# Joined square roots and expert choice for two graphs at a time in a graph layer with routed experts

## What was changed

The three Newton roots of a step (row variance of one graph, degrees of another, second variance of a third) become one root on 16 columns, `root`, with one guess, `guess`, at the start of ScalarE's step. The scaling by zero degrees is one instruction; the negated copy of the degrees goes, and the neighbours' weights are negated instead. Graphs 0 to 13 are taken in pairs for `choose`, `place` and `share` (8 row tiles at once, every second step), and graphs 14 and 15 each alone; scaling the logits stays for each graph. The ring of output rows goes from 3 to 4. The second normalising subtracts the mean and multiplies; the added 1 moves to the two halves' instructions. The weights' rests are made in 16 pieces inside the weave of the emptying steps, and the bias parts move from step 5 to step 18. The core of the diff:

```diff
-    PAYS = 3
+    PAYS = 4
+    GROUPS = [(g, g + 1) for g in range(0, B - 2, 2)] + [(B - 2,), (B - 1,)]
...
+            def guess(r):
+                if r.a:
+                    act.wait_ge(var_ready, r.a.n + 1)
+                if r.b:
+                    act.wait_ge(degc_ready, r.b.n + 1)
+                if r.c:
+                    act.wait_ge(var2_ready, r.c.n + 1)
+                act.activation(r.buf[:, 2, r.cols], r.buf[:, 0, r.cols], ACT.Ln).then_inc(logs_made, 1)
+                act.wait_ge(logs_made, r.no)
+                act.activation(r.buf[:, 1, r.cols], r.buf[:, 2, r.cols], ACT.Exp, scale=-0.5).then_inc(guess_ready, 1)
...
+            def root(r):
+                dve.wait_ge(guess_ready, r.no)
+                s = Steps(dve, root_steps, r.no - 1, 3)
+                weave(newton(s, *[r.buf[:, k, r.cols] for k in (0, 1, 2, 2, 3)]))
                 s.close()
-                dve.tensor_scalar(s_neg[g.par][:], s_deg[g.par][:, 1, :], -1.0, None, ALU.mult).then_inc(sdeg_ready, 1)
+                if r.b:
+                    g = r.b
+                    after(dve, v_ready, 2 * (g.n - 1))
+                    dve.scalar_tensor_tensor(out=s_deg[g.par][:].rearrange("p k t -> p (k t)"),
+                                             in0=deg[g.par][:].rearrange("p k t -> p (k t)"), scalar=0.0,
+                                             in1=r.buf[:, 3, T:3 * T], op0=ALU.not_equal, op1=ALU.mult).then_inc(sdeg_ready, 1)
...
# VectorE, one step
-            def graphs(g0, g1, g2, g3, g4, g5, g6):
-                weave(g5 and second_norm(g5), g6 and place(g6), g6 and share(g6))
+            def graphs(i, g0, g1, g2, g3, g4, g5, g6):
+                c5, c6, alone = group_done(g5), group_done(g6), i > B + 1
+                if g6 and alone:
+                    split(g6)
+                weave(g5 and second_norm(g5), c6 and place(c6), c6 and share(c6))
                 if g4:
                     combine(g4)
-                if g6:
+                if g6 and not alone:
                     split(g6)
-                weave(g5 and second_root(g5), g3 and scale_rows(g3))
+                if 0 < i < B + 5:
+                    root(Root(i, g1, g3, g5))
                 if g4:
                     outer(g4)
-                weave(g5 and choose(g5), in_turn(g1 and normalise(g1), g5 and second_normalise(g5), g0 and statistics(g0)))
+                if g5:
+                    scale_logits(g5)
+                weave(c5 and choose(c5),
+                      in_turn(g1 and normalise(g1), g5 and second_normalise(g5), g0 and statistics(g0),
+                              i >= B and rest_of_weights(*RESTS[i - B])),
+                      i == B + 2 and parts_of_bias())
                 if g4:
                     first_sum(g4)
                 if g2:
                     degrees(g2)
...
# ScalarE, one step
+                if i > 0:
+                    guess(Root(i, g1, g3, g5))
                 if g2:
                     evacuate(g2, 2)
...
-                if g2:
-                    degree_guess(g2)
...
                 if g4:
                     x1_out(g4)
-                    second_guess(g4)
-                if g0:
-                    first_guess(g0)
```

More of the change, by code:

```diff
@@ L34, in gnn_moe_kernel @@
     RING, HEAD = 12, 8
-    PAYS = 3
+    PAYS = 4
+    GROUPS = [(g, g + 1) for g in range(0, B - 2, 2)] + [(B - 2,), (B - 1,)]
+    GMAX = max(len(members) for members in GROUPS)
     assert N == T * P == 512 and D == P and E == 8 and B % 2 == 0 and HC == 2
@@ L116, in gnn_moe_kernel @@
         mv = pair_of("mv", [P, T, 2])
-        rs = pair_of("rs", [P, 4, T])
-        rstd = pair_of("rstd", [P, T])
+        roots = pair_of("roots", [P, 4, 4 * T])
         u_rows = pair_of("u_rows", [P, T, D])
@@ L129, in gnn_moe_kernel @@
         xo = pair_of("xo", [P, T * D])
-        pay = [sb(f"pay{i}", [P, T, ROW]) for i in range(PAYS)]
+        pay_all = sb("pay_all", [P, PAYS, T, ROW])
+        pay = [pay_all[:, i] for i in range(PAYS)]
         st2 = pair_of("st2", [P, T, 6])
         mv2 = pair_of("mv2", [P, T, 2])
-        rs2 = pair_of("rs2", [P, 4, T])
-        norm2 = pair_of("norm2", [P, 2, T])
         x2 = pair_of("x2", [P, T, D])
         x1_t = pair_of("x1_t", [P, T * P])
[L137 to L148, removed]
+        lo8 = pair_of("lo8", [P, GMAX * T, E])
+        eq8 = pair_of("eq8", [P, GMAX * T, E])
+        ky8 = pair_of("ky8", [P, GMAX * T, E])
+        l28 = pair_of("l28", [P, GMAX * T, E])
+        m4 = pair_of("m4", [P, 6, GMAX * T])
+        gap2 = pair_of("gap2", [P, 2, GMAX * T])
+        e8 = pair_of("e8", [P, 2, GMAX * T])
+        w4 = pair_of("w4", [P, 3, GMAX * T])
+        pick = pair_of("pick", [P, GMAX * T, NPAIR], BF16)
+        picked = pair_of("picked", [P, GMAX * T, NPAIR])
+        slot_f = pair_of("slot_f", [P, GMAX * T])
+        slot_all = sb("slot_all", [P, PAYS, T], I32)
         base_all = sb("base_all", [P, NPAIR])
@@ L239, in __init__, with group_of, group_done, root_of_rows @@
                 self.ring, self.lap = n % PAYS, n // PAYS
+        class Group:
+            def __init__(self, no):
+                self.no, self.par, self.first = no, no % 2, GROUPS[no][0]
+                self.graphs = [Item(n) for n in GROUPS[no]]
+                self.rows = len(self.graphs) * T
+                self.rings = slice(self.first % PAYS, self.first % PAYS + len(self.graphs))
+        def group_of(g):
+            return next(Group(no) for no, members in enumerate(GROUPS) if g.n in members)
+        def group_done(g):
+            return group_of(g) if g and g.n == GROUPS[group_of(g).no][-1] else None
+        class Root:
+            def __init__(self, no, a, b, c):
+                self.no, self.a, self.b, self.c = no, a, b, c
+                self.buf = roots[no % 2]
+                self.cols = slice(0 if a else T if b else 3 * T, 4 * T if c else 3 * T if b else T)
+        def root_of_rows(g):
+            return roots[(g.n + 1) % 2]
+        def root_of_degrees(g):
+            return roots[(g.n + 3) % 2]
+        def root_of_sums(g):
+            return roots[(g.n + 5) % 2]
         def pipeline(count, stages, step, between=None):
@@ L247, in pipeline @@
             for i in range(count + stages - 1):
-                step(*[at(i - j) for j in range(stages)])
+                step(i, *[at(i - j) for j in range(stages)])
                 if between:
@@ L287, in each, with per_tile @@
         def each(ap, n):
-            return ap.unsqueeze(2).broadcast_to([P, T, n])
-        def per_tile(ap, n):
-            return ap.unsqueeze(1).broadcast_to([P, T, n])
+            return ap.unsqueeze(2).broadcast_to([P, ap.shape[1], n])
+        def per_tile(ap, rows, n):
+            return ap.unsqueeze(1).broadcast_to([P, rows, n])
         def adj_loads(g):
             return g.turn + g.par
+        RESTS = [(0, 3), (3, 7), (7, 11), (11, 16), (16, 16), (16, 16)]
         U = 4
         ACT_PARTS = 3
-        POOL_BLANK, POOL_ALL = 5, 23
-        DVE_SHIFT, DVE_FOLD, DVE_PEAK, DVE_SCALE, DVE_ALL = 5, 7, 8, 22, 26
+        POOL_BLANK, POOL_ALL = 5, 25
+        DVE_SHIFT, DVE_FOLD, DVE_PEAK, DVE_SCALE, DVE_ALL = 6, 8, 9, 15, 31
         class Tile:
@@ L533, in evacuate @@
                                accum_out=deg[g.par][:, 1, t:t + 1]).then_inc(adj_t_ready, 1)
[L535 to L538, removed]
             def u_out(g):
@@ L578, in lead_x @@
                 act.wait_ge(x2_ready, g.n + 1)
-                act.activation(parts_of(pay[g.ring][:])[:, :, 0:D], x2[g.par][:], ACT.Copy).then_inc(lead_ready, 1)
+                act.activation(parts_of(pay[g.ring])[:, :, 0:D], x2[g.par][:], ACT.Identity, bias=1.0).then_inc(lead_ready, 1)
             def x1_out(g):
@@ L584, in x1_out, with gate_exp @@
                 act.activation(x1_t[g.par][:], bank_x[:], ACT.Copy).then_inc(x1_t_ready, 1)
[L586 to L589, removed]
+            def gate_exp(c):
+                act.wait_ge(gap_ready, c.no + 1)
+                after(act, pay_ready, c.no - 1)
+                act.activation(e8[c.par][:, :, 0:c.rows], gap2[c.par][:, :, 0:c.rows], ACT.Exp).then_inc(e_ready, 1)
             def lead_of_weights(part):
@@ L596, in lead_of_weights, with graphs @@
                 act.activation(w_all[:, es, 2 * layer, :], whole, ACT.Copy, scale=scale_f[:, layer:layer + 1]).then_inc(act_c, 1)
-            def graphs(g0, g1, g2, g3, g4, g5):
+            def graphs(i, g0, g1, g2, g3, g4, g5):
+                c5, alone = group_done(g5), i > B
+                if i > 0:
+                    guess(Root(i, g1, g3, g5))
                 if g2:
@@ L610, in graphs @@
                     sum_rows(g1)
-                if g5:
-                    gate_exp(g5)
+                if g5 and alone:
+                    lead_x(g5)
+                if c5:
+                    gate_exp(c5)
                 if g2:
@@ L616, in graphs @@
                     evacuate(g1, 0)
-                if g2:
-                    degree_guess(g2)
```

(120 more changed lines are left out.)

150 lines of the change are left out of this document (67 added, 83 removed).

## The program it belongs to

```python
x = x + gnn(layernorm(x), adj)
x = x + ffn(layernorm(x))

# gnn
xn = (x - mu) * rsqrt(var + 1e-5) * gamma + beta
s_out, s_in = rsqrt(adj.sum(1)), rsqrt(adj.sum(2))      # 0 where the sum is 0
L = eye - s_out[:, :, None] * adj * s_in[:, None, :]
return softplus(xn @ W_self + einsum('bij,bjf->bif', L, xn) @ W_neigh)

# ffn
logits = x @ Wg + bg + bias
topk_vals, topk_idx = top_k(logits, 2);  w = softmax(topk_vals)
y_e = relu(x @ W1[e] + b1[e]) @ W2[e] + b2[e]
return sum over the two chosen e of w_e * y_e
```

## Where the time went without the edit

| | |
|---|---|
| time, median of 3 | 436.06 us (434.52 to 436.93) |
| profiled execution | 437.23 us, span 435.5 us |
| VectorE (DVE) busy | 378.6 us, 87% |
| TensorE (PE) busy | 346.3 us, 80% |
| ScalarE (ACT) busy | 319.3 us, 73% |
| GpSimd (POOL) busy | 168.7 us, 39% |
| mean granted TensorE clock | 0.903 |

### Its profile

The page is one execution under the profiler, slowest core; times in us unless marked ns, Lnnn a source line. Parts: engine busy times, 40 slices in busy tenths (PEclk is TensorE's granted clock), DMA queues, the critical chain, the costliest instruction groups (busy, mean ns, idle before and its releaser), DMA issues.

```text
span 435.5 us, 13704 instructions
## 1 busy us (share of the span) xinstructions
PE 346.3 (80%) x3981; PEld 313.9 (72%) x3981; DVE 378.6 (87%) x1691; ACT 319.3 (73%) x826; POOL 168.7 (39%) x299
## 2 busy tenths in 40 slices
PE   2699878888878887788653249999989999999980
PEld 1566868787768887787652149988888988888870
DVE  2739999999999999999989738989989999999980
ACT  5558758879998898886521048998889998899950
POOL 8000003333322233333224503555545555555551
PEclk9799897989999989988885559999999999999995
DMA  7964424554444556522101253555654334333200
GB/s 228 340 186 144 133 77 132 194 191 151 164 160 133 178 196 194 195 75 63 38 25 61 86 144 106 158 175 161 186 171 110 105 110 117 98 84 87 55 2 0
DMA packets 51501, 56.77 MB, mean 130 GB/s; under 512 B 6492, under 2 KB 39670, under 8 KB 51457
## 3 DMA queue, kind: packets, MB, share of 16 engines
q1 hardware_dynamic: 44434, 43.40, 33.8%
q0 software_dynamic: 6016, 12.74, 8.3%
q10 hardware_dynamic: 1008, 0.14, 0.2%
HBM read 39.67 MB, written 18.41 MB: 133 GB/s over the span
## 4 chain that ended last, share of the span: by engine, by line
DVE 35%; PE 30%; issue 13%; SPq 9%; ACT 4%; DMA 4%; DVEq 1%; POOL 1%; ACTq 1%; POOLq 0%
PE bank_z L1071 6%; DVE pre L733 4%; PE bank_a L1206 3%; PE bank_a L1208 3%; PE bank_a L1207 3%; DVE x L783 3%; DVE st L758 3%; SPq L394 2%; SPq L395 2%; DVE u_rows L703 2%; SPq L391 2%; DVE pay L838 2%; DVE st L684 2%; SPq L384 2%; PE bank_p L1216 2%
## 5 line engine op out<-in xcount | busy, mean ns | idle before, releaser
L492 POOL DMA_INDIRECT out_dram<-yo,rows_in x92 | 90.7, 985 | 87.0 <-DVE yo L1003 62.8
L476 POOL DMA_INDIRECT sorted_rows<-pay,slot x64 | 64.1, 1002 | 128.1 <-DVE pay L838 113.5
L1071 PE MATMUL bank_z<-sv,adj_t 128*128 128x128 f32 x512 | 77.3, 316 | 26.7 <-ACT sv L558 26.7
L1071 PEld LDWEIGHTS bank_z<-sv,adj_t 128*128 128x128 f32 x512 | 73.1, 228 | 29.9 <-ACT sv L558 29.9
L648 ACT ACTIVATE w_two<-w_all 128x768 f16 x92 | 77.7, 845 | 0.5 <-issue 0.2
L990 DVE SCALAR_TENSOR_TENSOR hl<-bank_a,hh 128x512 f16<-128x512 f32 x92 | 63.4, 690 | 15.2 <-ACT hh L643 10.7
L1206 PE MATMUL bank_a<-xt,w_two 128*128 128x128 f16 x368 | 67.9, 222 | 1.6 <-ACT w_two L648 1.6
L1207 PE MATMUL bank_a<-xt,w_two 128*128 128x128 f16 x368 | 67.9, 222 | 0.0
L1208 PE MATMUL bank_a<-xt,w_two 128*128 128x128 f16 x368 | 67.8, 222 | 0.0
L643 ACT ACTIVATE hh<-bank_a 128x512 f16<-128x512 f32 x92 | 54.9, 597 | 17.3 <-PE bank_a L1208 14.6
L1042 PE MATMUL bank_a<-ident,adj_s 128*128 128x128 f32 x256 | 42.8, 293 | 7.7 <-DMA adj_s<-in_adj_dram 7.6
(11 more groups left out here) (225 smaller groups left out, 1045.0 us busy)
## 6 DMA issues: line engine op xcount, KB each, us to landing
adj_s<-in_adj_dram SPq DMA_DIRECT2D x15, 1024.0 KB, 6.1
rows_in<-sorted_rows SPq DMA_DIRECT2D x92, 130.0 KB, 2.2
x_s<-in_x_dram SPq DMA_DIRECT2D x16, 256.0 KB, 5.1
xr_s<-in_x_dram SPq DMA_DIRECT2D x16, 256.0 KB, 6.7
sorted_rows<-blank_rows SPq DMA_DIRECT2D x29, 130.0 KB
out_dram<-yo,rows_in POOLq DMA_INDIRECT x92
adj_s<-in_adj_dram SPq DMA_DIRECT2D x4, 256.0 KB, 5.6
w1f<-in_L_ffn_W_dram SPq DMA_DIRECT2D x1, 1024.0 KB, 9.0
```

What stands on the lines that cost most here:

```text
L476: pool.indirect_dma_start(sorted_rows[:, :], bass.IndirectOffsetOnAxis(ap=slot[g.ring][:, t:t + 1], axis=0), pay[g.ring][:, t, :], None).t ...
L492: pool.indirect_dma_start(out_rows, bass.IndirectOffsetOnAxis(ap=rows_in[:, n % RING, TOKEN:TOKEN + 1].bitcast(I32), axis=0), yo[n % U][:] ...
L1071: last_mm = pe.matmul(bank_z[:, r * P:(r + 1) * P], adj_t[g.par][:, t, r * P:(r + 1) * P], sv[g.par][:, t, :], start=(t == 0 and r == 0), ...
```

## Forecast, written ahead of the run

The prediction took VectorE to bound the graph stage: 10 us saved in eleven full steps, about 4 in emptying and about 2 in filling, 16 us in sum, so 420 us, between 411 and 429.

## On the chip

Faster: a run takes 3.6% less time than it did.

The changed kernel took 420.07 us (median of 4, 419.79 to 420.56) against 436.11 us for the kernel before, measured with it (median of 4, 434.52 to 436.93): a ratio of 0.9638, 95% interval 0.9609 to 0.9667, 16.0 us less. The profiled execution took 419.96 us (span 418.2).

A forecast was written before the change was run, and what follows sets the result against it.

The forecast's parts named there:

- VectorE as the limit: Graph stage before the change: VectorE busy 29.45 of 30 us, setting a step of 12.31 us.
- The step of 11.4 us with a long and a short interval: Full steps: choosing and placing a pair lengthen every second interval; 11.4 us on average, 0.9 saved per step.
- The choice's stretch: Choice, normalising and statistics, 5.50 us before: 5.9 with a pair's choice, 3.7 without, 0.7 less on average.
- The short interval: Full step without choosing and placing: ScalarE rules, needing some 10 us with the roots merged.
- what the forecast had worked out for VectorE alone: Full steps: after the cuts VectorE needs about 10.9 us a step, not all of which arrives.
- The eleven full steps: Graph stage's full steps: 0.9 us saved in each of eleven, 10 us together.
- The roots: Woven roots with outer sum, 1.80 us: one root of three chained steps and one product takes 0.4 us less.
- The terms at the ends: Emptying and filling steps of the graph stage: about 4 us and about 2 us saved.
- The six steps in which the pipeline empties: Still VectorE's; shorter root, skipped choices and weight rests filling waits give about 4 us.
- the steps in which it fills: Filling steps, with the bias parts moved out of them, give about 2 us.
- The other side: Full steps: ScalarE waits for second statistics, TensorE at lower clock sets 12.6 us; ends at 440 us, slower 0.04.

## Afterwards

### Why the prediction was right, and where not

**The total and its main cause.** The forecast of 420 us, from VectorE's program order in the graph stage, met 420.07. The main cause is the pairing: with each graph chosen, placed and shared alone and all the rest of the change kept, the kernel took 430.57 us, so two thirds of the 16 us come from the seven choices and placings of sixteen that are gone. The other 5.5 to 6 us go mostly with the small VectorE instructions dropped at the roots: a usual full step without the pairing took 11.88 us instead of 12.27, 4.3 us over eleven steps; no run puts these instructions back alone. That the total came within 0.1 us is luck in part: errors of several microseconds cancelled, as told below.

**VectorE as the limit: right.** The step of 12.3 us was said to be VectorE's own. In the kernel before, the profile lists one wait of VectorE for another engine from 70 to 185 us, 0.8 us for TensorE. With three quarters of ScalarE's row sums left out it stayed at 435.18 us (ratio 0.9978, 0.9955 to 1.0002) with steps of 12.27. A lowered TensorE clock can have cost little there: the eleven full steps are only 2.0 us longer than eleven times 12.27.

**The step of 11.4 us with a long and a short interval: right, its last quarter of a microsecond by luck.** The choice's stretch was forecast at 5.9 us with a pair's choice and 3.7 without, and measured 5.87 and 3.64. The short interval was said to be ScalarE's, at some 10 us; it is 9.8, and with ScalarE's row sums cut it fell to 9.29 and the kernel to 415.89 us. There a long and a short interval make 21.80 us, 10.9 a step, which is just what the forecast had worked out for VectorE alone. The eleven full steps gave 10.5 us where 10 were forecast (136.97 to 126.48). The forecast's own terms make some 12.3 us for the long interval (12.31, less 0.4 at the roots, and 0.4 more for a pair's choice) and 10 for the short one, 11.15 on average, and it gave no reason for the rest up to 11.4. What filled it had not been foreseen: the joint guess stands behind the parts of the weights in ScalarE's order, so in two intervals VectorE waited 1.44 us and they took 10.82 (with those parts moved to where ScalarE idles, the full steps took 2.1 us less); and six of the eleven intervals are long, five short.

**The roots: right in size, wrong in cause.** One step of the forecast was wrong: that "one root of three chained steps and one product takes 0.4 us less". The stretch from the roots to the scaled logits did lose 0.46 us (1.80 to 1.34), but with separate roots and the rewritten scaling it lost 0.39 already: the saving is four small instructions fewer, not the joining. Two chains woven into each other had already hidden most of each other's waits. The whole kernel with separate roots took 421.02 us (419.57 to 421.55 against 419.79 to 420.56), so joining is worth 1 us by the medians, hardly clear of their spread, and 1.7 in the traces: 0.6 for a pair of steps, most of it the root of the row variance in the step without a choice, where nothing fills its waits, less the two intervals in which the joint guess comes late.

**The terms at the ends: both mis-sized, and their errors cancel.** The six steps in which the pipeline empties were to give 4 us and gave 1.2 (47.88 to 46.70); the steps in which it fills were to give 2 with the bias parts moved out of them, and gave 5.3 (29.92 to 24.67). In the last filling step no choice is made any more, since the first graph waits for its partner; that is worth 2.3 us, which the sum had left out. And the bias parts were taken to be filler in the emptying steps: with them back in the last filling step the kernel took 419.12 us, not to be told from 420.07, but in the trace they cost 1.8 us there and spare 2.7 in the emptying, so moving them lost about 0.9 us. The emptying steps without them took 43.99 us, 3.9 less than before.

**The other side.** A late start of ScalarE's step with TensorE at a lower clock, at 440 us, did not come: TensorE kept a granted clock of 1.00 from 60 to 187 us of the changed kernel, busy 109.24 of 127, and no step of the eleven is longer than 12.88.

### What to carry to other kernels

Many tiny dependent instructions on the limiting engine cost by their number, so doing them once for two graphs saved more than joining chains that a weave had already overlapped; measure a stretch in pairs of steps, since the saving comes in every second one. Before several early results are merged into one late one, see what stands ahead of it in the producing engine's order: one 1.04 us part ahead of the joint guess took back the gain of that step (10.82 us, against 10.2 with separate guesses). And a filler is free only where the wait is still empty and the instruction can overlap its neighbours.

### What the runs showed of the hardware

A chain of VectorE instructions on 4 to 16 columns, each waiting for the last one's result, advances 0.20 to 0.21 us at a time (0.16 to 0.18 us each; the joint root from 141.06 on, with starts at 141.26, 141.47 and 141.68), while the two woven chains of the kernel before start an instruction every 0.07 to 0.12 us (151.38 to 152.05). So separate roots with seven woven instructions took 0.81 us (141.69 to 142.50), and one with four chained ones 0.74 (141.06 to 141.80). The Trainium skill's page "VectorE: DVE Perf Modes", section "Rules for kernel authors", says of chained operations "Minimize op *count*, not sems". Here the waits counted too, since three instructions fewer saved only 0.07 us; the measurement decides.

Doubling the width cost little: most of the choice's instructions on whole rows took 0.20 to 0.23 us on 64 columns and 0.17 to 0.19 on 32, in the changed kernel and with each graph alone.

Six of the eight instructions of the bias parts work on partitions from 32 or from 64 on, and these did not overlap their neighbours: 0.34 us of normalising from 197.49, the next start at 197.84; 0.29 us from 198.15, the next at 198.47. Among instructions that start at partition 0 the next one began before the end, by 0.08 us in this row of the kernel without the bias parts there: 0.48 us from 198.34, the next at 198.74. The Trainium skill's page "VectorE: DVE Perf Modes", section "Two Vector instructions with no wait between them", has a rule for it, given as a model: an instruction whose input or output begins in another group of 32 partitions than the last one's did starts only when all earlier ones have finished. The trace agrees with these starts.

TensorE's granted clock averaged 0.93 over the kernel before from 65 to 202 us. In one step there it fell to 0.50 (1.2 of 2.4 GHz) in the window 130 to 132 us, after it had been busy only 2.32 of the 4 us ahead, with a wait of 1.69 us for scaled rows; sixteen products, begun at 128.88, took 3.48 us then and 2.05 at the full clock in the kernel after. That step took 12.56 us and its neighbours 12.27.

```profile
128.88 3.48 PE L1071 MATMUL bank_z<-sv,adj_t 128*128 128x128 f32 x16 [1.69 <-ACT sv L558]
```
